# Fused attention block: scaling by the softmax sum as one VectorE operation, the final add on GpSimd, and another order of work on VectorE and ScalarE

**Profile.** One profiled execution on the slowest core, in us unless ns is written; L12 is line 12 of the kernel. 1 busy time (PEld: TensorE's weight loads), 2 busy tenths in 40 slices (PEclk: granted clock), 3 DMA queues, 4 the chain that ended last, 5 costly groups with the idle time before them and its releaser, 6 DMA issues. The chain is left out here.

```text
span 5313.9 us, 177339 instructions
## 1 busy us (share of the span) xinstructions
PE 5260.1 (99%) x51224; PEld 4017.8 (76%) x51224; DVE 5029.7 (95%) x15394; ACT 4772.2 (90%) x19460; POOL 3642.2 (69%) x2056
## 2 busy tenths in 40 slices
PE   7999999999999999999999999999999999999999
PEld 5777777777777777777777777777777777777777
DVE  7999999999999999999999999999999999999998
ACT  6999999999999999999999999999999999999998
POOL 5666666666666666666666666666666666666665
PEclk9999999999999999999999999999999999999999
DMA  6777777777777777777777777777777777777776
GB/s 132 153 153 152 153 153 153 153 153 153 153 153 152 153 153 153 153 153 154 153 153 153 153 153 153 153 153 153 153 153 153 153 153 153 153 153 153 153 152 129
DMA packets 4294236, 806.27 MB, mean 152 GB/s; under 512 B 4294208, under 2 KB 4294208, under 8 KB 4294208
## 3 DMA queue, kind: packets, MB, share of 16 engines
q1 hardware_dynamic: 4294208, 805.93, 78.1%
HBM read 537.10 MB, written 268.44 MB: 152 GB/s over the span
## 5 line engine op out<-in xcount | busy, mean ns | idle before, releaser
L252 POOL TENSOR_TENSOR x_weighted<-x_in,row_weights 128x1024 f32<-128x1024 f32 x1024 | 2425.5, 2369 | 1554.9 <-issue 1159.7
L300 ACT ACTIVATE probs<-score_ps,neg_top 128x128 f32<-128x128 f32 x8192 | 2876.6, 386 | 0.0
L385 DVE SCALAR_TENSOR_TENSOR y<-o_ps,inv_sum,x_scaled_rows 128x64 f32<-128x64 f32 x8192 | 1665.5, 276 | 218.2 <-DVE inv_sum L378 213.3
L300 ACT ACTIVATION_READ_ACCUMULATOR probs<-score_ps,neg_top 128x1 f32 x8192 | 1854.2, 226 | 0.0
L461 PE MATMUL probsT_ps<-ident,probs 128*128 128x128 f32 x8192 | 1286.8, 280 | 2.5 <-ACT probs L300 2.0
L257 POOL TENSOR_TENSOR x_scaled_rows<-x_weighted,out_bias 128x512 f32<-128x512 f32 x1024 | 1216.0, 1187 | 90.7 <-POOL x_weighted L252 20.2
L392 DVE TENSOR_REDUCE row_stat<-score_ps 128x8 f32<-128x1024 f32 x1024 | 1244.2, 1215 | 6.5 <-PE score_ps L474 6.5
L474 PE MATMUL score_ps<-xT,g 64*128 64x128 f32 x16384 | 1190.8, 285 | 1.9 <-ACT g L284 1.9
L485 PE MATMUL u_ps<-probsT,x_in 128*64 128x128 f32 x16384 | 1120.6, 279 | 0.0
L474 PEld LDWEIGHTS score_ps<-xT,g 64*128 64x128 f32 x16384 | 994.6, 187 | 128.0 <-ACT g L284 5.0
L501 PE MATMUL g_ps<-xT,w_g 128*128 128x512 f32 x2048 | 1051.0, 595 | 2.9 <-DVE xT L425 2.9
(11 more groups left out here) (65 smaller groups left out, 1332.1 us busy)
## 6 DMA issues: line engine op xcount, KB each, us to landing
x_quads<-in_x SPq DMA_DIRECT2D x4096, 64.0 KB, 2.2
x_in<-in_x SPq DMA_DIRECT2D x1024, 256.0 KB, 2.9
out<-y SPq DMA_DIRECT2D x1024, 256.0 KB, 2.7
norm_row<-in_L_conv_gamma SPq DMA_DIRECT2D x1, 32.0 KB, 3.7
norm_row<-in_L_conv_beta SPq DMA_DIRECT2D x1, 32.0 KB, 3.7
norm_row<-in_L_conv_moving_mean SPq DMA_DIRECT2D x1, 32.0 KB, 4.2
norm_row<-in_L_conv_moving_var SPq DMA_DIRECT2D x1, 32.0 KB, 4.3
norm_row<-in_L_conv_bo SPq DMA_DIRECT2D x1, 32.0 KB, 4.3
```

What stands on the lines that cost most here:

```text
L252: nc.gpsimd.tensor_tensor(x_weighted[:, n % 2, :, 0:2 * C].rearrange("p s (h c) -> p s h c", h=2), x_in[:, n % 8, :, None, :].broadcast_to ...
L300: last = nc.scalar.activation(probs[:, n % 2, q, :], score_ps[n % 2][:, q // PAIRS, q % PAIRS * W:(q % PAIRS + 1) * W], ACT.Exp, bias=neg_ ...
L385: last = nc.vector.scalar_tensor_tensor(y[:, s, q, :], o_rows[:, q, :], inv_sum[:, s, q:q + 1], x_scaled_rows[:, n % 8, q, :], ALU.mult, A ...
```

**Timings so far.**

- time, median of 3 runs: 5316.65 us
- the profiled execution's own time: 5315.75 us
- span of its trace: 5313.9 us
- span over 1024 groups: 5.19 us
- TensorE matmul (PE) busy: 5260.1 us, 99%
- VectorE (DVE) busy: 5029.7 us, 95%
- ScalarE (ACT) busy: 4772.2 us, 90%
- ScalarE idle before its copy of g, and before its copy of the second half (probsT): 290.5 us, 230.5 us
- GpSimd (POOL) busy: 3642.2 us, 69%
- granted TensorE clock: 0.999 of full speed

**Task.**

```python
B, H, W, C = (64, 128, 128, 64)
xn = (x - moving_mean) * jax.lax.rsqrt(moving_var + BN_EPS) * gamma + beta
q = xn @ Wq + bq
k = xn @ Wk + bk
v = xn @ Wv + bv
scores = jnp.einsum('bhid,bhjd->bhij', q, k) * d ** (-0.5)
attn = jax.nn.softmax(scores, axis=-1)
out = jnp.einsum('bhij,bhjd->bhid', attn, v)
out = out @ Wo + bo
return xn + out
```

**Patch.**

- VectorE makes `attn = o * inv_sum` for all 8 rows in one `tensor_tensor` with `inv_sum` broadcast along the channels, in place of eight `scalar_tensor_tensor`. GpSimd adds `x_scaled_rows` to it and gives `y`, as the last operation of its step. TensorE's first `o` product now waits for `attn`, not for `y`.
- VectorE's order becomes: attn (t-3), maxima (t), the two small sums that give `neg_top` (t), copy `uT` (t-2), constant (t+1), block transpose (t+2), reciprocal (t-2). Before, the reciprocal (t-3) stood directly ahead of `y`, and `uT` ahead of the small sums.
- ScalarE's order becomes: copy of the first half (t-1), exponential 0 (t), copy of g (t+1), exponential 1 (t), copy of the second half (t-1), exponentials 2 to 7 (t). Before, all eight exponentials stood behind the three copies.

```diff
@@ -55,6 +55,7 @@
         probsT = sb("probsT", [128, 2, GROUP, W])
         uT = sb("uT", [128, 2, PAIRS, W])
         inv_sum = sb("inv_sum", [128, 4, GROUP])
+        attn = sb("attn", [128, 4, GROUP, C])
         y = sb("y", [128, 4, GROUP, C])
 
 
@@ -109,6 +110,7 @@
         probsT_a_kept = sem_ring("probsT_a_kept")
         probsT_b_kept = sem_ring("probsT_b_kept")
         sum_inverted = sem_ring("sum_inverted")
+        attn_kept = sem_ring("attn_kept")
         x_weighed = sem_ring("x_weighed")
         x_scaled = sem_ring("x_scaled")
         y_found = sem_ring("y_found")
@@ -256,6 +258,14 @@
                         pool.wait_ge(y_found[s], uses(r, n - 8))
                     nc.gpsimd.tensor_tensor(x_scaled_rows[:, n % 8], x_weighted[:, n % 2, :, 0:C], bias_b,
                                             ALU.add).then_inc(x_scaled[s], 1)
+                n = t - 3
+                if exists(r, n, peeled):
+                    s = parts(n)
+                    pool.wait_ge(attn_kept[s], uses(r, n))
+                    pool.wait_ge(x_scaled[s], uses(r, n))
+                    if exists(r, n - 4, peeled):
+                        pool.wait_ge(y_stored[s], dma_uses(r, n - 4))
+                    nc.gpsimd.tensor_tensor(y[:, s], attn[:, s], x_scaled_rows[:, n % 8], ALU.add).then_inc(y_found[s], 1)
 
             pipeline(pool, step, dma=True)
 
@@ -267,6 +277,24 @@
 
             probsT_rows = probsT_ps[:].rearrange("p (s w) -> p s w", s=HALF)
 
+            def exponentials(r, n, peeled, rows):
+                if not exists(r, n, peeled):
+                    return
+                s = parts(n)
+                if 0 in rows:
+                    act.wait_ge(neg_top_found[s], uses(r, n))
+                    if exists(r, n - 2, peeled):
+                        act.wait_ge(probsT_b_made[parts(n - 2)], uses(r, n - 2))
+                    if exists(r, n - 4, peeled):
+                        act.wait_ge(sum_inverted[s], uses(r, n - 4))
+                for q in rows:
+                    last = nc.scalar.activation(probs[:, n % 2, q, :], score_ps[n % 2][:, q // PAIRS, q % PAIRS * W:(q % PAIRS + 1) * W],
+                                                ACT.Exp, bias=neg_top[:, s, q:q + 1], accum_out=prob_sum[:, s, q:q + 1])
+                    if q == HALF - 1:
+                        last.then_inc(probs_a_found[s], 1)
+                    if q == GROUP - 1:
+                        last.then_inc(probs_b_found[s], 1)
+
             def step(r, t, peeled):
                 n = t - 1
                 if exists(r, n, peeled):
@@ -275,6 +303,7 @@
                     if exists(r, n - 2, peeled):
                         act.wait_ge(u_made[parts(n - 2)], uses(r, n - 2))
                     nc.scalar.activation(probsT[:, n % 2, 0:HALF, :], probsT_rows, ACT.Copy).then_inc(probsT_a_kept[s], 1)
+                exponentials(r, t, peeled, range(0, 1))
                 n = t + 1
                 if exists(r, n, peeled):
                     s = parts(n)
@@ -283,25 +312,13 @@
                         act.wait_ge(scores_made[s], uses(r, n - 4))
                     nc.scalar.activation(g[:, s].rearrange("p k w -> p (k w)"), g_ps[:],
                                          ACT.Identity, bias=g_bias[:, 0:1]).then_inc(g_kept[s], 1)
+                exponentials(r, t, peeled, range(1, 2))
                 n = t - 1
                 if exists(r, n, peeled):
                     s = parts(n)
                     act.wait_ge(probsT_b_made[s], uses(r, n))
                     nc.scalar.activation(probsT[:, n % 2, HALF:GROUP, :], probsT_rows, ACT.Copy).then_inc(probsT_b_kept[s], 1)
-                n = t
-                if exists(r, n, peeled):
-                    s = parts(n)
-                    act.wait_ge(neg_top_found[s], uses(r, n))
-                    if exists(r, n - 2, peeled):
-                        act.wait_ge(probsT_b_made[parts(n - 2)], uses(r, n - 2))
-                    if exists(r, n - 4, peeled):
-                        act.wait_ge(sum_inverted[s], uses(r, n - 4))
-                    for q in range(GROUP):
-                        last = nc.scalar.activation(probs[:, n % 2, q, :], score_ps[n % 2][:, q // PAIRS, q % PAIRS * W:(q % PAIRS + 1) * W],
-                                                    ACT.Exp, bias=neg_top[:, s, q:q + 1], accum_out=prob_sum[:, s, q:q + 1])
-                        if q == HALF - 1:
-                            last.then_inc(probs_a_found[s], 1)
-                    last.then_inc(probs_b_found[s], 1)
+                exponentials(r, t, peeled, range(2, GROUP))
 
             act.wait_ge(dve_setup, DVE_READY)
             pipeline(act, step)
@@ -374,17 +391,12 @@
                 n = t - 3
                 if exists(r, n, peeled):
                     s = parts(n)
-                    dve.wait_ge(probs_b_found[s], uses(r, n))
-                    nc.vector.reciprocal(inv_sum[:, s, :], prob_sum[:, s, :]).then_inc(sum_inverted[s], 1)
                     dve.wait_ge(sum_inverted[s], uses(r, n))
                     dve.wait_ge(o_made[s], uses(r, n))
-                    dve.wait_ge(x_scaled[s], uses(r, n))
                     if exists(r, n - 4, peeled):
-                        dve.wait_ge(y_stored[s], dma_uses(r, n - 4))
-                    for q in range(GROUP):
-                        last = nc.vector.scalar_tensor_tensor(y[:, s, q, :], o_rows[:, q, :], inv_sum[:, s, q:q + 1],
-                                                              x_scaled_rows[:, n % 8, q, :], ALU.mult, ALU.add)
-                    last.then_inc(y_found[s], 1)
+                        dve.wait_ge(y_found[s], uses(r, n - 4))
+                    nc.vector.tensor_tensor(attn[:, s], o_rows, inv_sum[:, s, :, None].broadcast_to([128, GROUP, C]),
+                                            ALU.mult).then_inc(attn_kept[s], 1)
                 n = t
                 if exists(r, n, peeled):
                     s = parts(n)
@@ -392,14 +404,6 @@
                     nc.vector.tensor_reduce(row_stat[:, s, :, ROW_MAX].rearrange("p (h k) -> p h k", h=2),
                                             score_ps[n % 2][:].rearrange("p h (k w) -> p h k w", k=PAIRS),
                                             AX_X, ALU.max).then_inc(max_found[s], 1)
-                n = t - 2
-                if exists(r, n, peeled):
-                    s = parts(n)
-                    dve.wait_ge(u_made[s], uses(r, n))
-                    if exists(r, n - 2, peeled):
-                        dve.wait_ge(o_made[parts(n - 2)], uses(r, n - 2))
-                    nc.vector.tensor_copy(uT[:, n % 2], u_ps[:].rearrange("p (k w) -> p k w", k=PAIRS)) \
-                        .then_inc(u_kept[s], 1)
                 n = t
                 if exists(r, n, peeled):
                     s = parts(n)
@@ -410,6 +414,14 @@
                     dve.wait_ge(top_found[s], uses(r, n))
                     nc.vector.tensor_reduce(neg_top[:, s, :], row_stat[:, s, :, ROW_CONST:NEG_SUM + 1], AX_X,
                                             ALU.add).then_inc(neg_top_found[s], 1)
+                n = t - 2
+                if exists(r, n, peeled):
+                    s = parts(n)
+                    dve.wait_ge(u_made[s], uses(r, n))
+                    if exists(r, n - 2, peeled):
+                        dve.wait_ge(o_made[parts(n - 2)], uses(r, n - 2))
+                    nc.vector.tensor_copy(uT[:, n % 2], u_ps[:].rearrange("p (k w) -> p k w", k=PAIRS)) \
+                        .then_inc(u_kept[s], 1)
                 n = t + 1
                 if exists(r, n, peeled):
                     s = parts(n)
@@ -424,6 +436,11 @@
                         dve.wait_ge(scores_made[s], uses(r, n - 4))
                     nc.vector.transpose(xT[:, s].rearrange("p k w -> p (k w)"),
                                         x_quads[:, s].rearrange("p k w -> p (k w)")).then_inc(xT_kept[s], 1)
+                n = t - 2
+                if exists(r, n, peeled):
+                    s = parts(n)
+                    dve.wait_ge(probs_b_found[s], uses(r, n))
+                    nc.vector.reciprocal(inv_sum[:, s, :], prob_sum[:, s, :]).then_inc(sum_inverted[s], 1)
 
             pipeline(dve, step, dma=True)
 
@@ -505,7 +522,7 @@
                     s = parts(n)
                     pe.wait_ge(u_kept[s], uses(r, n))
                     if exists(r, n - 1, peeled):
-                        pe.wait_ge(y_found[parts(n - 1)], uses(r, n - 1))
+                        pe.wait_ge(attn_kept[parts(n - 1)], uses(r, n - 1))
                     nc.tensor.matmul(o_pairs[:, :, 0, :], uT[:, n % 2, 0, :], w_o_all, start=True, stop=True)
                 n = t - 1
                 if exists(r, n, peeled):
```

**Effect.** Run time went down by 2.4%.

The changed kernel takes 5188.82 us (median; 5187.74 to 5189.26) where the kernel before takes 5316.47 us beside it. The ratio is 0.976, with a 95% interval of 0.9743 to 0.9777: 2.4% faster, 128 us. It lies inside the predicted range of 5110 to 5245 us, 24 us above the predicted 5165 us.

A forecast was written before the change was run, and what follows sets the result against it. With VectorE down to about 4.0 us a step, TensorE and GpSimd were to bound the kernel at 5.0 to 5.1 us; 1024 steps of 5.04 us and a few us at the ends gave 5165 us, range 5110 to 5245.

The forecast's parts named there:

- forecast step of 5.04 us: Whole changed kernel: TensorE and GpSimd end close together at 5.0 to 5.1 us, taken as 5.04 us a step.
- VectorE sets the pace before: Kernel before: VectorE has no idle time in its 5.19 us step except 0.21 us ahead of y.
- 0.21 us wait ahead of y: VectorE before: y waits 0.21 us for the reciprocal just before it; the change takes away most of this.
- uT, behind the small sums, ends just in time for TensorE: VectorE after: maxima can start 1.1 us into the step, uT ends about 2.3 us later, in time behind g.
- TensorE's need of about 5.0 us: TensorE after: about 5.0 us a step, from 5.10 us less 0.1 us of waiting.
- 0.1 us of waiting: TensorE before: of the 0.97 us from g's start to the first o product, only about 0.1 us is waiting.
- GpSimd's need of 5.0 us: GpSimd after: three operations, 2.37 + 1.19 + 1.19 = 4.75 us, and with gaps 5.0 us a step.
- gap of 0.09 us ahead of each operation: GpSimd after: about 0.09 us idle ahead of each of its three operations, as before x_scaled_rows.
- The feared case: GpSimd becomes the pace: 0.2 us ahead of each operation, step 5.35 us, kernel 5480 us; any slower result got 0.05.
- two breaks in ScalarE's row of exponentials: ScalarE after: breaks cost about 0.13 us each, filling its 0.5 us of idle; it stays below 4.9 us.
- only a few us stand outside the steps: Start and end of the changed kernel: a few us beside 1024 steps of 5.04 us.
- 5.19 us that the prediction took for its step: Kernel before: the step lasts 5.19 us, with VectorE setting the pace.

**Why the time was in the predicted range, and which steps behind it were wrong.**

The main cause of the gain is that the eight y operations left a closed loop over two engines, which set the step of 5.15 us before. Its hops, from start to start in one step: y to maxima 1.54 us, maxima to uT 1.13, uT to TensorE's first o product 0.74, three hops on TensorE through the last o product 0.33, 0.43 and 0.77, and 0.16 to the next y (0.26 in other steps), 5.10 us together. Two runs show the loop. With 506.7 us of VectorE's work cut outside it (the constant reduced from 5 columns instead of 65) the kernel took 5316.49 us, unchanged; with the two small sums put into it, ahead of uT, and y left on VectorE (and ScalarE's new order), it took 5734.49 us, 418 us more: 0.41 us a step, as much as uT started later.

In the changed kernel one scaling operation of 0.69 us stands in the place of the eight (1.54 us from y to the maxima before), and it is done before the scores are, so that y's part of the loop is gone. With the work moved and the old orders kept the kernel took 5055.88 us, 260.5 us less than before. The new order of VectorE, uT behind the two small sums, gave half of it back: with only uT put ahead of them again the changed kernel took 5053.65 us, against 5188.82 us, so it costs 135.2 us. ScalarE's new order and the place of the reciprocal come out at 2.2 us of gain (5053.65 against 5055.88 us). 5316.4 - 260.5 - 2.2 + 135.2 is 5188.9 us, the measured time but for 0.1 us.

The forecast step of 5.04 us was close to the measured 5.02 us by luck. It came from an engine time of about 5.0 us for TensorE and for GpSimd, where both fit into 4.89 us; and the 0.13 us that the late uT costs, at which nothing was put, filled the difference.

Point by point:

- That VectorE sets the pace before, having no idle time but ahead of y, was wrong. It was 95% busy, but with a tenth of its work cut outside the loop the kernel took 5316.49 us, unchanged, and the idle time ahead of y grew by 504.9 us. A full-looking engine was on a loop with TensorE, and its other work filled the wait for o_ps. The prediction came out well all the same, because the operations that the change took away happened to be those of the loop.
- That the 0.21 us wait ahead of y is a wait for the reciprocal, and mostly goes, was wrong. The page named the reciprocal as the releaser, but the wait was for o_ps: in the kernel before y starts 0.1 to 0.2 us behind the end of the last o product. In the kernel after, the idle time ahead of the scaling is 467.4 us, more than the 218.2 us ahead of y before, and it costs nothing.
- That uT, behind the small sums, ends just in time for TensorE was the step that failed most. Its time was right: about 1.1 + 2.3 = 3.4 us into the step was forecast, and 1.21 us to the maxima, 1.55 us to uT and 0.68 us for uT make 3.44 us. But it was set against the product, and the product's weights are uT, which have to be loaded first. Behind the small sums uT starts 0.41 us later (1.55 us behind the maxima instead of 1.14). Ahead of them the weight load starts 0.39 us before its product, beside the g product; behind them load and product start together, 0.89 us behind the g product instead of 0.86, and the next work follows the product after 0.32 us instead of 0.22. So 0.41 us of delay cost 0.13 us a step. The path scores - maxima - small sums - uT - o products - next scores closes at 1.21 + 1.26 + 0.29 + 0.74 + 0.32 + 0.44 + 0.76 = 5.02 us, the whole step.
- TensorE's need of about 5.0 us was too much, by 0.11 us. At its own limit the step is 4.89 us, in the three kernels with the scaling moved, uT ahead of the small sums and the g product whole (5052.92 to 5055.88 us). The prediction took 0.1 us of waiting off the quicker steps of 5.10 us in the kernel before; it was 0.21 us, because the wait for uT cost twice, before the o product (0.97 us behind g instead of 0.86) and behind it (0.33 us to the transposes instead of 0.22). That TensorE is the limit at 4.89 us is shown by cutting a quarter of the g product, 0.21 us: the kernel took 4939.10 us, a step of 4.78 us. There the path over the maxima and uT closes again, so that only half of the cut was gained.
- GpSimd's need of 5.0 us was too much as well. The prediction priced a gap of 0.09 us ahead of each operation; with uT first the same work ran at 4.89 us a step. The add itself took 1.27 us, not 1.19. With uT first and half of x_scaled_rows left out the time was 5052.92 us, against 5053.65 us with all of it, so GpSimd did not hold the step at 97% busy. The feared case, GpSimd as the pace at 5480 us, didn't occur.
- That each of the two breaks in ScalarE's row of exponentials costs about 0.13 us was wrong, without effect on the sum. At the same step of 4.89 us, with uT ahead of the small sums, ScalarE was busy for 4612.6 us with two copies between the exponentials and for 4743.2 us with all eight exponentials in a row, 0.13 us a step less with the breaks.
- That only a few us stand outside the steps was wrong. 5188.8 - 1024 x 5.023 is about 45 us: the first scores start at 30.7 us, and the last at 5169.6 us. The kernel before has about as much, 46 us, outside its steps of 5.15 us, and the 5.19 us that the prediction took for its step, the span over 1024 groups, contain them. The forecast step of 5.04 us was 0.017 us too long; 17 us too much in the steps and 41 us too little at the ends make the 24 us by which the prediction missed.

TensorE's matmul rows are busy for 99% in the kernel before, after and with uT first, while the step goes from 5.15 to 5.02 and 4.89 us. The busy share of the weight loads is 76%, 77% and 81%. The Trainium skill, Perfetto Trace Analysis, section Identifying the Most-Contended Engine, says that matmul busy time doesn't tell how near to its limit TensorE is, and names the share of peak arithmetic and the busy share of the weight loads to use instead; the three shares of the weight loads here agree. The same section takes the busy share of VectorE as a fair measure of how near it is to its limit; here 95% was no limit, as the kernel with 506.7 us less work on VectorE was no faster.

The Trainium skill, TensorE: Matmul & The Clock Gate, section Step-by-step: what each phase is for, says that the next weights can load while the current matmul runs. The trace agrees where uT is early: the load starts at 2602.11 us, the product at 2602.50 us, and the g product started at 2601.64 us. With uT behind the small sums the load and its product start together, and nothing of the load is hidden.

**What to carry to other kernels.**

Before an engine is called the limit, follow one step from start to start until it closes: if the sum of the hops is the step, a loop sets it, and only the operations in that loop are worth taking out or keeping short; a page that shows the engine full, and the releaser it names, can hide that. The quick test is to cut work on that engine outside the loop. When an operation feeds a matmul as its weights, it is due earlier than the product by the weight load (here 0.39 us ahead was early enough, 0.17 us was not), and work that can wait belongs behind it, above all small operations that wait for one another.

**What the runs showed of the hardware that was not expected.**

- Two dependent VectorE reductions from 16 to 8 values a partition, 0.17 us each, delayed the next operation by 0.41 us: in the changed kernel the first starts 1.26 us behind the maxima, where an independent copy starts 1.14 us behind them, the second 0.20 us behind the first, and the copy 0.09 us behind the second.
- How far ahead of the first o product its weight load starts decides how soon the next work follows the product: 0.22 us behind it when the load starts 0.39 us ahead, 0.29 us when 0.17 us ahead, and 0.32 us when both start together. With the product's own delay of 0.03 us that is 0.13 us a step, 2.6% of the changed kernel's time.
- GpSimd ran three operations of 2.37, 1.19 and 1.28 us in a step of 4.89 us, busy 97% by its rows, and was still not the limit: with half of the second operation left out the time went from 5053.65 to 5052.92 us.
